# Attention scores from float32r high and low parts in one 54-row stack a head, with score units and query-major units alternating one by one on TensorE

## The chip, the cores and the metric

One core of one Trainium2 chip runs the whole program in one launch. The metric is the device time of one execution in microseconds (us). Below, PE is TensorE's matrix unit, DVE is VectorE, ACT is ScalarE, POOL is GpSimd and SP is SyncE, which issues most DMAs.

## The reference

The program is two layers over x of 4 x 1024 tokens and 256 features. Layer 0 adds a selective scan and a routed mixture of experts. Layer 1, where the change lies, adds attention and experts with a capacity:

```
xn = layernorm(x)
qkv = (xn @ Wqkv + bqkv).reshape(B, L, 3, 16, 16)        # 4 x 1024 tokens, 16 heads of 16
scores = einsum('bqhd,bkhd->bhqk', q, k) / sqrt(16)
scores = scores + slopes[h] * -abs(key - query)           # ALiBi
out = einsum('bhqk,bkhd->bqhd', softmax(scores), v) @ Wout + bout
x = x + out + capacity_experts(xn)
```

## The kernel before

The stages run one after another, each a block that ends in a barrier of all engines: layer 0 up to 909 us, `project_qk` (L1016), the capacity experts (L1623), `attention` (L1147) and `project_out` (L1503).

`project_qk` turns the 4096 tokens in 8 groups of 512 into q and k. PE makes 16 matmuls a group (L1072). DVE adds the bias and scales q (L1088), ACT cuts a bf16 high part (L1103), POOL the rest (L1117), ACT the middle part (L1105) and DVE the low part (L1094). SP stores each part as often as it stands in a stack, 12 stores of 256 KB a group in runs of 1 KB (L1058): 96 stores, 25.2 MB.

`attention` goes over 32 pairs of heads, each with 1024 queries and keys. For a pair it makes the scores twice.

- **Query-major units** (`first`, L1343) make 128 queries x 512 keys of both heads, to find each query's maximum. There are 16 a pair. The operands are bf16 stacks of 52 rows (3 parts of 16 rows and 4 bias rows), the one head on partitions 0 to 63 and the other on 64 to 127, so that their matmuls (L1351) run side by side on two halves of the array. The block on the diagonal is corrected by four small matmuls (L1358). DVE takes the maximum of two heads (L1467). Two units fit in PSUM, so unit u waits for the maximum of unit u-2 (`s1_read`).
- The maxima of a pair are negated, cut in two parts, transposed, and written by 8 small DMAs (L1244) as two more rows of the score stack.
- **Score units** (`second`, L1368) make 128 keys x 512 queries of one head, from bf16 stacks of 102 rows (6 parts), over the whole array: L1378 and L1386 left and right of the diagonal, L1382 for its correction. There are 32 a pair, four for each of 8 key blocks. ACT takes the exponential (L1441). Three PSUM banks hold them, so unit u waits for the exponential of unit u-3 (`score_free`).
- **Values** (`values`, L1390) multiply a key block's four probability tiles by v in float32 on four column tiles of the array (L1399). DVE copies the pair's sum out of PSUM (L1498).

The order on PE is written by hand in `both`. Of a key block these are: three score units, two query-major units of a later pair, the fourth score unit, and the values of the key block before. The query-major units run LEAD = 4 units ahead of the next pair. After the eighth key block the values of blocks 6 and 7 stand one behind the other, and the next pair's first score unit waits for that pair's maxima. Two sets of stacks are kept (RING = 2); SP loads a pair's with 15 DMAs and stores its result with 8.

Of the kernel before, what the change touches and what calls it, by code (L numbers as in the profile page):

```python
# [1015 lines left out]
def project_qk(nc, signals, X, xnT, w, q_dram, k_dram, start):  # L1016


# [4 lines left out]
    with phase(nc, signals) as stack:  # L1023
# [4 lines left out]
        full = [m.sb(f"qk_full{s}", [P, RT, N]) for s in range(2)]  # L1028
        rest = [m.sb(f"qk_rest{s}", [P, RT, N]) for s in range(2)]
        part = [m.sb(f"qk_part{s}", [P, 3, RT, N], BF16) for s in range(2)]  # L1030
        loaded = m.sem("qk_w_loaded")
        qk_done, full_ready, high_ready, rest_ready, mid_ready, low_ready = (
            m.sem("qk_done"), m.sem("qk_full_ready"), m.sem("qk_high_ready"), m.sem("qk_rest_ready"),
            m.sem("qk_mid_ready"), m.sem("qk_low_ready"))
# [3 lines left out]

        COPIES = [[(dram, tile, row) for dram, tile, rows in ((q_dram, 0, Q_PARTS), (k_dram, HC, K_PARTS))
                   for row in range(len(rows)) if rows[row] == part_no] for part_no in range(3)]  # L1040
        PER_STORE = 16 * (len(Q_PARTS) + len(K_PARTS))

        @block.sync
        def _(sp):
            sp.dma_start(wqk[:], w["qk"]).then_inc(loaded, 16)
            sp.dma_start(bqk[:], w["b_qk"]).then_inc(loaded, 16)
            sp.dma_start(q_unit[:], w["q_unit"]).then_inc(loaded, 16)
            start["load"](sp, 0)
            for s in range(2):
                sp.sem_inc(qk_stored[s], PER_STORE)  # L1050

            def store(g, s, turn):

                for part_no, ready, count in ((0, high_ready, g + 1), (1, mid_ready, g + 1), (2, low_ready, made(g))):
                    sp.wait_ge(ready, count)
                    for dram, tile, row in COPIES[part_no]:
                        dst = dram[bass.ds(turn * HEADS, HEADS), :, row, s * N:(s + 1) * N].rearrange("(c h) d t -> (h d) c t", c=HC)
                        sp.dma_start(dst, part[s][:, part_no, tile:tile + HC, :]).then_inc(qk_stored[s], 16)  # L1058

            by_twos(sp, GROUPS, store)  # L1060
            for s in range(2):
                sp.wait_ge(qk_stored[s], PER_STORE * (GROUPS // 2 + 1))

        @block.tensor
        def _(pe):
            pe.wait_ge(loaded, 48)

            def project(g, s, turn):
                pe.wait_ge(full_ready, reusable(g))
# [4 lines left out]
                last.then_inc(qk_done, 1)  # L1074

            by_twos(pe, GROUPS, project)

        @block.vector
        def _(dve):
            dve.wait_ge(loaded, 48)  # L1080
            dve.sem_inc(full_ready, 2)
            dve.sem_inc(low_ready, 2)

            def fill(g, s, turn):
                dve.wait_ge(qk_done, g + 1)
                dve.wait_ge(rest_ready, reusable(g))
                for r in range(RT):
                    last = nc.vector.tensor_scalar(full[s][:, r, :], ps[:, s * RT + r, :], bqk[:, r:r + 1],  # L1088
                                                   q_unit[:, 0:1] if r < HC else 1.0, ALU.add, ALU.mult)
                last.then_inc(full_ready, 1)  # L1090

            def low(g, s, turn):
                dve.wait_ge(mid_ready, g + 1)
                nc.vector.tensor_tensor(part[s][:, 2, :, :], rest[s][:], part[s][:, 1, :, :], ALU.subtract).then_inc(low_ready, 1)  # L1094

            software_pipelined(dve, GROUPS, fill, low)

        @block.scalar
        def _(act):
            def parts(g, s, turn):  # L1100
                act.wait_ge(full_ready, made(g))
                act.wait_ge(qk_stored[s], (turn + 1) * PER_STORE)
                nc.scalar.copy(part[s][:, 0, :, :], full[s][:]).then_inc(high_ready, 1)  # L1103
                act.wait_ge(rest_ready, made(g))
                nc.scalar.copy(part[s][:, 1, :, :], rest[s][:]).then_inc(mid_ready, 1)  # L1105

            by_twos(act, GROUPS, parts)

        @block.gpsimd
        def _(pool):  # L1110
            pool.sem_inc(rest_ready, 2)
            start["gather"](pool, 0)

            def rests(g, s, turn):
                pool.wait_ge(high_ready, g + 1)
                pool.wait_ge(low_ready, reusable(g))
                nc.gpsimd.tensor_tensor(rest[s][:], full[s][:], part[s][:, 0, :, :], ALU.subtract).then_inc(rest_ready, 1)  # L1117

            by_twos(pool, GROUPS, rests)

Q_PARTS = (0, 0, 1, 0, 2, 1)
K_PARTS = (0, 1, 0, 2, 0, 1)
PART_ROWS = HD * len(Q_PARTS)
FIRST_PARTS = 3
FIRST_PART_ROWS = HD * FIRST_PARTS

BIAS_ROWS, MAX_ROWS = 4, 2
SCORE_ROWS = PART_ROWS + BIAS_ROWS  # L1130
STACK = SCORE_ROWS + MAX_ROWS
FIRST_ROWS = FIRST_PART_ROWS + BIAS_ROWS
ROW_TILE = P // 2
SLOPES = HEADS // 2
# [3 lines left out]
assert PAIRS == NT and PAIRS % 2 == 0  # L1138
# [3 lines left out]
LEAD = 4  # L1142
# [4 lines left out]
def attention(nc, signals, X, v, q_dram, k_dram, o_dram, s_dram, route, y_dram, w, const):  # L1147

    RING = 2
    UNITS = 2 * QT  # L1150
    SCORES = 4 * QT
    with phase(nc, signals) as stack:
        m = stack.memory
        q3 = [m.sb(f"q_first{s}", [P, SEQ], BF16) for s in range(RING)]
        k3 = [m.sb(f"k_first{s}", [P, 2, SEQ], BF16) for s in range(RING)]
        qs = [[m.sb(f"q_stack{s}_{h}", [STACK, SEQ], BF16) for h in range(2)] for s in range(RING)]
        ks = [[m.sb(f"k_stack{s}_{h}", [STACK, 2, SEQ], BF16) for h in range(2)] for s in range(RING)]
        vs = [m.sb(f"v_stage{s}", [P, 2, QT, 2 * HD]) for s in range(RING)]
# [3 lines left out]
        neg = m.sb("neg_top", [P, 2, 2, QT], BF16)  # L1162
        negT = m.sb("neg_top_t", [P, 4 * QT], BF16)
        osb = [m.sb(f"o_stage{s}", [P, 512]) for s in range(RING)]
        fix_t = m.sb("fix_by_key", [P, SLOPES, P], BF16)
        tri_q = m.sb("tri_by_query", [P, 2, P], BF16)
        tri_k = [m.sb(f"tri_by_key{s}", [P, 2, P], BF16) for s in range(RING)]
        identb = m.sb("ident_bf", [P, P], BF16)
        first_tables_loaded, tables_loaded = m.sem("attn_first_tables_loaded"), m.sem("attn_tables_loaded")
        first_loaded, stack_loaded = m.sems("first_stack_loaded", RING), m.sems("stack_loaded", RING)  # L1170
        max_loaded = m.sems("max_loaded", RING)
# [5 lines left out]
        o_read, o_stored = m.sem("o_read"), m.sems("o_stored", RING)  # L1177

        ids = [[m.sb(f"moe_from{k}_{s}", [P, 1], I32) for s in range(RING)] for k in range(2)]
# [806 lines left out]
```

## Time and profile before

| | |
|---|---|
| median of 3 runs | 2091.96 us (2089.88 to 2095.32) |
| the profiled execution | 2090.55 us, its span 2088.7 us |
| granted TensorE clock, mean | 0.934 |
| PE busy | 1739.1 us, 83% |
| DVE, ACT, POOL busy | 1182.9, 837.0, 360.3 us |
| HBM read, written | 137.62 MB, 54.53 MB |

The profile gives, for each engine, the time in which at least one of its instructions was running. Since matmuls are pipelined, two that follow each other overlap in these records. What one costs is thus the distance from its start to the next start, which is shorter than its duration. A row of the timeline joins instructions of one line that follow one another (xN), and the bracket behind it says how long the engine was idle before and what released it.

### The profile page before, as it was taken

To read this page: it belongs to the slowest core of one execution; us is meant where nothing else is said; L and a number is where in the kernel's file an instruction comes from. 1 tells how busy PE (TensorE), PEld (TensorE's weight loads), DVE (VectorE), ACT (ScalarE), POOL (GpSimd) and SP (SyncE) were. 2 spreads that over 40 slices of the span, in tenths; PEclk is the share of its full clock that TensorE was granted. 3 is DMA by queue.
4 is the path that set the end of the run, shared out by engine and by line. 5 is a ranking of instruction groups with operands and counts; after the bars stand their busy time and mean duration, and the time that the engine had idled before them with its cause. 6 is when DMAs were issued, how large, how long until landed. Compare 5 with 4: busy or idle time off the path is not lost. (4 is left out here: it accounts for less than half of the span.)

```text
span 2088.7 us, 38275 instructions
## 1 busy us (share of the span) xinstructions
PE 1739.1 (83%) x10960; PEld 997.7 (48%) x10961; DVE 1182.9 (57%) x1733; ACT 837.0 (40%) x1599; POOL 360.3 (17%) x520
## 2 busy tenths in 40 slices
PE   4449899999997996656599499999999999999946
PEld 4326466666664886522599233333333333333315
DVE  4641222222223675655455478888788888888813
ACT  2212122222222332214344066666666666666630
POOL 0040211111113341024450101111111111111100
PEclk9999899999998998868799699999999999999978
DMA  4161111111112121139544323333343333333326
GB/s 150 35 208 47 33 45 45 45 45 45 45 45 83 41 63 53 53 119 341 174 144 135 99 59 89 95 95 93 84 97 100 95 94 95 89 89 89 76 55 207
DMA packets 146055, 192.96 MB, mean 92 GB/s; under 512 B 25153, under 2 KB 96705, under 8 KB 146017
## 3 DMA queue, kind: packets, MB, share of 16 engines
q1 hardware_dynamic: 135456, 163.63, 26.4%
q0 software_dynamic: 10560, 28.85, 5.4%
q8 instruction: 20, 0.33, 0.1%
q14 instruction: 19, 0.15, 0.0%
HBM read 137.62 MB, written 54.53 MB: 92 GB/s over the span
## 5 line engine op out<-in xcount | busy, mean ns | idle before, releaser
L1467 DVE TENSOR_REDUCE top<-ps_attn 128x2 f32<-128x1024 f32 x512 | 600.4, 1220 | 144.2 <-PE ps_attn L1351 68.5
L1441 ACT ACTIVATE prob<-ps_attn 128x512 f32<-128x512 f32 x1024 | 530.6, 603 | 330.8 <-PE ps_attn L1382 158.6
L1378 PE MATMUL ps_attn<-q_stack,k_stack 102*128 102x512 bf16 (+3 forms) x768 | 240.3, 348 | 58.7 <-DMA q_stack<-neg_top_t 51.2
L1399 PE MATMUL ps_attn<-prob,v_stage 128*32 128x512 f32 x2048 | 268.3, 607 | 0.0
L1351 PE MATMUL ps_attn<-k_first,q_first 52*128 52x512 bf16 (+3 forms) x1408 | 183.3, 337 | 29.2 <-DMA tri_by_key<-in_tri_by_key 15.0
L1386 PE MATMUL ps_attn<-q_stack,k_stack 102*128 102x512 bf16 (+3 forms) x640 | 188.6, 321 | 0.0
L1378 PEld LDWEIGHTS ps_attn<-q_stack,k_stack 102*128 102x128 bf16 x768 | 75.0, 98 | 211.9 <-issue 109.9
L999 DVE TENSOR_TENSOR hidden<-silu,ps_routed 128x512 f32<-128x512 f32 x72 | 49.5, 688 | 214.9 <-PE ps_routed L927 214.9
L927 PE MATMUL ps_routed<-wg,rows_t 128*128 x288 | 137.5, 600 | 1.2 <-ACT rows_t L966 0.7
L1297 POOL COPY v_stage<-v 128x128 f32 (+1 forms) x64 | 23.0, 386 | 668.6 <-PE ps_attn L1399 668.5
L936 PE MATMUL ps_routed<-wd,hidden_t 128*128 x576 | 136.2, 379 | 1.0 <-DVE hidden_t L1004 1.0
L927 PE MATMUL ps_routed<-wu,rows_t 128*128 x288 | 136.6, 597 | 0.0
L936 PEld LDWEIGHTS ps_routed<-wd,hidden_t 128*128 128x128 f32 x576 | 109.4, 190 | 46.3 <-issue 35.2
L1386 PEld LDWEIGHTS ps_attn<-q_stack,k_stack 102*128 102x128 bf16 x640 | 60.3, 100 | 123.4 <-ACT prob L1441 107.3
L1382 PE MATMUL ps_attn<-fix_by_key,ident_bf 128*128 (+1 forms) x512 | 116.0, 227 | 0.0
L1004 DVE COPY hidden_t<-ps_routed 128x512 f32<-128x512 f32 x72 | 49.8, 692 | 116.2 <-PE ps_routed L918 116.2
L976 ACT COPY y_rows<-ps_routed 128x256 f32<-128x256 f32 x72 | 26.8, 373 | 208.0 <-PE ps_routed L936 208.0
L1351 PEld LDWEIGHTS ps_attn<-k_first,q_first 52*128 52x128 bf16 x1408 | 52.5, 95 | 111.8 <-DVE top L1467 56.4
L971 ACT ACTIVATE silu<-ps_routed 128x512 f32<-128x512 f32 x72 | 43.0, 597 | 120.4 <-PE ps_routed L927 120.4
L927 PEld LDWEIGHTS ps_routed<-wu,rows_t 128*128 128x128 f32 x288 | 55.3, 192 | 70.0 <-issue 70.0
L895 POOL DMA_INDIRECT rows<-xn_rows_dram,row_tokens x72 | 70.3, 976 | 58.4 <-POOL row_tokens L892 58.4
L1399 PEld LDWEIGHTS ps_attn<-prob,v_stage 128*32 128x32 f32 x2048 | 43.4, 108 | 67.6 <-ACT prob L1441 45.2
(223 smaller groups left out, 2707.4 us busy)
## 6 DMA issues: line engine op xcount, KB each, us to landing
k_stack<-k_dram SPq DMA_DIRECT2D x64, 384.0 KB
q_dram<-qk_part SPq DMA_DIRECT2D x48, 256.0 KB, 3.1
k_dram<-qk_part SPq DMA_DIRECT2D x48, 256.0 KB, 3.2
k_first<-k_dram SPq DMA_DIRECT2D x128, 96.0 KB
q_stack<-q_dram SPq DMA_DIRECT2D x64, 192.0 KB
y_rows_dram<-y_rows SPq DMA_DIRECT2D x72, 128.0 KB, 1.7
xn_rows_dram<-xn_stage SPq DMA_DIRECT2D x64, 128.0 KB, 1.7
wi_raw<-in_wi SPq DMA_DIRECT2D x8, 1024.0 KB, 5.4
```

The lines of the kernel that those rows point to most:

```text
L895: nc.gpsimd.indirect_dma_start(xg[s][:], None, xn_dram, bass.IndirectOffsetOnAxis(ap=ids[s][:, 0:1], axis=0)).then_inc(gathered[s], 16)
L927: last = nc.tensor.matmul(ps[:, bank, :], xt[s][:, k, :], wt[:, bass.ds(e, 1), k, :], start=(k == 0), stop=(k == HC - 1))
L936: last = nc.tensor.matmul(ps_y, ht[s][:, c, :], wd[:, bass.ds(e, 1), c, :], start=(c == 0), stop=(c == IC - 1))
L999: nc.vector.tensor_tensor(h[s][:], sg[s][:], ps[:, 2 + s, :], ALU.mult).then_inc(h_ready, 1)
L1004: nc.vector.tensor_copy(ht[s][:], ps_ht[s]).then_inc(ht_ready, 1)
L1351: last = T.matmul(ps[:, 2 * half + h, a - half * 512:b - half * 512], q3[s][tile, qb * P:(qb + 1) * P], k3[s][tile, side, a:b], start=not ...
L1378: last = T.matmul(ps[:, bank, a - lo:512], ks[s][h][0:STACK, 0, keys], qs[s][h][0:STACK, a:hi], start=True, stop=True, skip_group_check=True)
L1382: last = T.matmul(ps[:, bank, cut - lo:cut - lo + P], identb[:], fix_t[:, bass.ds(slope_of(p), 1), :], start=False, stop=True, skip_group_ ...
L1386: last = T.matmul(ps[:, bank, 0:b - lo], ks[s][h][0:STACK, 1, keys], qs[s][h][0:STACK, lo:b], start=not opened, stop=True, skip_group_chec ...
L1399: last = T.matmul(ps[32 * c:32 * c + 32, 6, :], vs[s][:, h, kb, :], prob[kb % 2][:, c, :], start=(kb == 0), stop=(kb == QT - 1))
L1441: nc.scalar.activation(prob[kb % 2][:, c, :], ps[:, SCORE_BANKS[u % 3], :], ACT.Exp, scale=UNIT[c // 2]).then_inc(exp_ready, 1)
L1467: V.reduce_max(top[:, half, :, qb], ps[:, 2 * half:2 * half + 2, :], AX.X).then_inc(s1_read, 1)
```

## The change

In `project_qk` the parts are now float32r (a float32 rounded to fewer bits, which PE takes in a single pass). ACT reads PSUM, adds the bias and writes the high part, four times a group; DVE reads PSUM again and writes the low part, four times a group. The scale of q is folded into its weights and bias by two DVE operations ahead of the first matmul. POOL does nothing here any more. Each part is stored once: 4 stores of 512 KB a group in runs of 2 KB, 32 stores, 16.8 MB. A table of bias rows (100 x 1024) is loaded, rounded by ACT and stored to DRAM once. PE releases ACT after each two matmuls, not after 16.

In `attention` one stack a head of 54 rows (3 parts, 4 bias rows, 2 rows of maxima) serves both kinds of unit, and `second` makes both heads of a unit side by side, as `first` does. A key block has two such units instead of four. Each fills two of the three score banks, so it waits for the exponential of the first head of the unit before. The correction on the diagonal is four bf16 matmuls side by side (L1346) in the place of the full-array L1382. ACT waits once for two exponentials. LEAD is 8, RING is 4, a pair's stacks come by 13 loads four pairs ahead. The first key block of the next pair stands ahead of the last `values` of this one.

```diff
-                nc.scalar.copy(part[s][:, 0, :, :], full[s][:]).then_inc(high_ready, 1)
+                    nc.scalar.activation(part[s][:, 0, r, :], ps[:, s * RT + r, :], ACT.Identity, bias=bqk[:, r:r + 1]).then_inc(high_ready, 1)
...
-                nc.vector.tensor_tensor(part[s][:, 2, :, :], rest[s][:], part[s][:, 1, :, :], ALU.subtract).then_inc(low_ready, 1)
+                    nc.vector.scalar_tensor_tensor(part[s][:, 1, r, :], ps[:, s * RT + r, :], bqk[:, r:r + 1], part[s][:, 0, r, :],
+                                                   ALU.add, ALU.subtract).then_inc(low_ready, 1)
...
-                nc.gpsimd.tensor_tensor(rest[s][:], full[s][:], part[s][:, 0, :, :], ALU.subtract).then_inc(rest_ready, 1)
...
-LEAD = 4
+LEAD = 8
...
-            def second(p, s, kb, h, half):
-
-                u = (kb * 2 + h) * 2 + half
-                bank = SCORE_BANKS[u % 3]
-                pe.wait_ge(exp_ready, score_free(p, u))
...
+            def second(p, s, kb, half):
+
+                u = (kb * 2 + half) * 2
+                banks = [SCORE_BANKS[(u + h) % 3] for h in range(2)]
+                pe.wait_ge(exp_ready, score_free(p, u + 1))
+                for n, (side, a, b) in enumerate(second_ranges(kb, half)):
+                    for h in range(2):
+                        tile = head_rows(h)
+                        last = T.matmul(ps[:, banks[h], a - half * 512:b - half * 512], ks[s][tile, side, kb * P:(kb + 1) * P].bitcast(F22),
+                                        qs[s][tile, a:b].bitcast(F22), start=n == 0, stop=True, skip_group_check=True)
...
-                for kb in range(QT):
-                    for n, (h, half) in enumerate(((0, 0), (0, 1), (1, 0), (1, 1))):
-                        second(p, s, kb, h, half)
-                        if n == 2:
-                            for d, u in ahead[kb * 2:kb * 2 + 2]:
...
-                    if kb > 0:
-                        values(p, s, kb - 1)
-                values(p, s, QT - 1)
+                second(p, s, kb, 0)
+                for d, u in ahead(kb, more)[0:1]:
+                    query_unit(d, u)
+                second(p, s, kb, 1)
+                for d, u in ahead(kb, more)[1:2]:
+                    query_unit(d, u)
+
+            def body(p, s, turn, more=2):
+
+                for kb in range(1, QT):
+                    scores(p, s, turn, kb, more)
+                    values(p, s, kb - 1)
+                if more:
+                    scores(p + 1, (s + 1) % RING, turn + (s + 1) // RING, 0, 2 if more == 2 and not isinstance(p, int) else more - 1)
+                values(p, s, QT - 1)
...
-                        act.wait_ge(s2_done, p * SCORES + u + 1)
+                        if c % 2 == 0:
+                            act.wait_ge(s2_done, (p * SCORES + u) // 2 + 1)
```

PE inside a pair, one key block, before. In these rows k_first and q_first are the query-major stacks, q_stack and k_stack the score stacks, and the tables tri and fix hold the diagonal's correction.

```order
L1378 MATMUL ps_attn<-q_stack_0,k_stack_0 128x256
L1382 MATMUL ps_attn<-fix_by_key,ident_bf 128x128
L1386 MATMUL ps_attn<-q_stack_0,k_stack_0 128x256
L1372 REGISTER_ALU
L1378 MATMUL ps_attn<-q_stack_0,k_stack_0 128x512
L1372 REGISTER_ALU
L1378 MATMUL ps_attn<-q_stack_1,k_stack_1 128x256
L1382 MATMUL ps_attn<-fix_by_key,ident_bf 128x128
L1386 MATMUL ps_attn<-q_stack_1,k_stack_1 128x256
L1346 REGISTER_ALU
L1351 MATMUL ps_attn<-k_first,q_first 128x512 x2
```

Another query-major unit, the fourth score unit and the values follow there. The same key block now, up to its values:

```order
L1340 MATMUL ps_attn<-q_stack,k_stack 128x256 x4
L1346 MATMUL ps_attn<-tri_by_query,tri_by_key 128x128 x4
L1313 REGISTER_ALU
L1317 MATMUL ps_attn<-k_stack,q_stack 128x512 x2
L1336 REGISTER_ALU
L1340 MATMUL ps_attn<-q_stack,k_stack 128x512 x2
L1313 REGISTER_ALU
L1317 MATMUL ps_attn<-k_stack,q_stack 128x384 x2
L1317 MATMUL ps_attn<-k_stack,q_stack 128x128 x2
L1323 MATMUL ps_attn<-tri_by_key,tri_by_query 128x128 x4
L1352 ISA
L1359 MATMUL ps_attn<-prob,v_stage 32x512 x4
```

Four score units of one head have become two of both heads (x2 and x4 are the heads side by side), and a query-major unit stands behind each.

PE where a pair ends, before: the values of key blocks 6 and 7, then the next pair's first score units.

```order
L1392 ISA
L1399 MATMUL ps_attn<-prob,v_stage 32x512 x4
L1392 ISA
L1399 MATMUL ps_attn<-prob,v_stage 32x512 x4
L1372 ISA
L1378 MATMUL ps_attn<-q_stack_0,k_stack_0 128x512
```

And now, from the values of key block 6 on:

```order
L1359 MATMUL ps_attn<-prob,v_stage 32x512 x4
L1366 ISA
L1336 ISA
L1340 MATMUL ps_attn<-q_stack,k_stack 128x512 x2
L1346 MATMUL ps_attn<-tri_by_query,tri_by_key 128x128 x4
L1313 REGISTER_ALU
L1317 MATMUL ps_attn<-k_stack,q_stack 128x512 x2
L1336 REGISTER_ALU
L1340 MATMUL ps_attn<-q_stack,k_stack 128x512 x2
```

The wait for the maxima (L1366) has the values of block 6 before it and those of block 7 after it, with four units between.

## Rows read from the trace of the kernel before

**Rows 1.** The page: busy time, and two of its groups (busy, mean ns | idle before, releaser).
```profile
PE 1739.1 (83%) x10960; PEld 997.7 (48%) x10961; DVE 1182.9 (57%) x1733; ACT 837.0 (40%) x1599; POOL 360.3 (17%) x520
...
L1467 DVE TENSOR_REDUCE top<-ps_attn 128x2 f32<-128x1024 f32 x512 | 600.4, 1220 | 144.2 <-PE ps_attn L1351 68.5
L1441 ACT ACTIVATE prob<-ps_attn 128x512 f32<-128x512 f32 x1024 | 530.6, 603 | 330.8 <-PE ps_attn L1382 158.6
```
**Rows 2.** Windows: length, then busy per engine, granted clock, DMA share, GB/s.
```profile
940.00:960.00 20.00, 20.00 (x48) 8.78 (x47) 11.15 (x13) 9.57 (x6) 10.12 (x3) 1.00 1.01 341
...
1500.00:1600.00 100.00, 91.96 (x799) 34.85 (x794) 83.32 (x92) 65.46 (x128) 11.89 (x24) 1.00 0.39 93
```
**Rows 3.** Copies of pairs' sums out of PSUM: ns min/median/max, first and last start.
```profile
L1498 DVE COPY o_stage<-ps_attn x32: 681/684/692, 1227.5 to 2013.5; 128x512 f32<-128x512 f32 x32
```
**Rows 4.** Timeline of PE inside a pair: start, us, instructions [idle before, releaser].
```profile
1514.37 1.06 PE L1399 MATMUL ps_attn<-prob,v_stage 128*32 128x512 f32 x8
1515.37 0.28 PE L1378 MATMUL ps_attn<-q_stack,k_stack 102*128 102x256 bf16 x1
...
1516.25 0.61 PE L1351 MATMUL ps_attn<-k_first,q_first 52*128 52x512 bf16 x6
1516.69 0.28 PE L1358 MATMUL ps_attn<-tri_by_key,tri_by_query 64*128 64x128 bf16 x4
1516.90 0.39 PE L1378 MATMUL ps_attn<-q_stack,k_stack 102*128 102x512 bf16 x1
1517.22 0.64 PE L1399 MATMUL ps_attn<-prob,v_stage 128*32 128x512 f32 x4
```
**Rows 5.** Timeline where a pair ends, all engines.
```profile
1505.50 1.58 ACT L1441 ACTIVATE prob<-ps_attn 128x512 f32<-128x512 f32 x3
1505.51 3.22 SPq L1244 DMA_DIRECT2D q_stack<-neg_top_t  x5
...
1506.37 1.92 PE L1399 MATMUL ps_attn<-prob,v_stage 128*32 128x512 f32 x16
1507.13 0.26 PEld L1399 LDWEIGHTS ps_attn<-prob,v_stage 128*32 128x32 f32 x8 [0.60 <-ACT prob L1441]
...
1509.88 0.39 PE L1378 MATMUL ps_attn<-q_stack,k_stack 102*128 102x512 bf16 x1 [1.59 <-DMA q_stack<-neg_top_t]
```
**Rows 6.** Matmuls of `project_qk`: ns min/median/max, first and last start.
```profile
L1072 PE MATMUL ps_qk<-xn_t,w_qk x128: 592/592/1214, 914.8 to 971.6; 128*128 x128
```
**Rows 7.** Timeline of SP where `project_qk` ends and the next stage starts.
```profile
1002.62 0.68 SPq L1058 DMA_DIRECT2D k_dram<-qk_part  x1
1006.28 0.36 SPq L1811 DMA_DIRECT2D b_out<-in_b_out  x1
```
**Rows 8.** Groups by line: ACT's function over a 128x512 PSUM bank, in layer 0.
```profile
L626 ACT ACTIVATE gelu_z<-ps_scan,b_z 128x512 f32<-128x512 f32 x16 | 10.1, 684 | 14.0 <-PE ps_scan L591 13.9
```
**Rows 9.** Timeline of PE, float32r matmuls of layer 0's shared expert, after a wait.
```profile
676.00 0.73 PE L714 MATMUL ps_shared<-x_shared_high,wg_shared_high 128*128 128x512 f32 x2 [4.01 <-DVE x_shared_low L800]
676.56 0.78 PE L714 MATMUL ps_shared<-x_shared_low,wg_shared_high 128*128 128x512 f32 x2
```
**Rows 10.** The same, in an unbroken stretch.
```profile
730.02 0.62 PE L714 MATMUL ps_shared<-x_shared_high,wu_shared_low 128*128 128x512 f32 x2
730.47 0.61 PE L714 MATMUL ps_shared<-x_shared_high,wg_shared_high 128*128 128x512 f32 x2
```
**Rows 11.** Timeline inside a pair: a bf16 weight load, its matmuls, the exponential behind.
```profile
1518.21 0.10 PEld L1378 LDWEIGHTS ps_attn<-q_stack,k_stack 102*128 102x128 bf16 x1 [0.84 <-ACT prob L1441]
1518.22 0.23 PE L1378 MATMUL ps_attn<-q_stack,k_stack 102*128 102x128 bf16 x1
...
1518.35 0.33 PE L1386 MATMUL ps_attn<-q_stack,k_stack 102*128 102x384 bf16 x1
...
1518.79 1.08 ACT L1441 ACTIVATE prob<-ps_attn 128x512 f32<-128x512 f32 x2 [0.79 <-PE ps_attn L1386]
```
**Rows 12.** Windows again (columns as in rows 2): the first pair's query-major units alone.
```profile
1175.00:1200.00 25.00, 14.11 (x96) 4.89 (x96) 23.43 (x24) 0.00 (x0) 0.00 (x0) 0.50 0.56 139
```

More of the change, by code:

```diff
@@ L1027, in project_qk @@
         q_unit = m.sb("q_unit", [P, 1])
[L1028 to L1034, printed above, removed]
+        q_unit_row = m.sb("q_unit_row", [P, D])
+        part = [m.sb(f"qk_part{s}", [P, 2, RT, N], F22) for s in range(2)]
+        bias_rows = m.sb("bias_rows", list(w["bias_rows"].shape))
+        bias_cut = m.sb("bias_rows_cut", list(w["bias_rows"].shape), F22)
+        bias_loaded, bias_ready, bias_stored = m.sem("bias_rows_loaded"), m.sem("bias_rows_ready"), m.sem("bias_rows_stored")
+        loaded, scaled = m.sem("qk_w_loaded"), m.sem("qk_w_scaled")
+        qk_done, high_ready, low_ready = m.sem("qk_done"), m.sem("qk_high_ready"), m.sem("qk_low_ready")
         qk_stored = m.sems("qk_stored", 2)
@@ L1073, in project, with _, high @@
                                                 start=(k == 0), stop=(k == HC - 1))
-                last.then_inc(qk_done, 1)
+                    last.then_inc(qk_done, 1)
             by_twos(pe, GROUPS, project)
+        @block.scalar
+        def _(act):
+            act.wait_ge(scaled, 2)
+            def high(g, s, turn):
+                act.wait_ge(qk_stored[s], (turn + 1) * PER_STORE)
+                for r in range(RT):
+                    act.wait_ge(qk_done, g * RT + r + 1)
+                    nc.scalar.activation(part[s][:, 0, r, :], ps[:, s * RT + r, :], ACT.Identity, bias=bqk[:, r:r + 1]).then_inc(high_ready, 1)
+            by_twos(act, GROUPS, high)
+            act.wait_ge(bias_loaded, 16)
+            nc.scalar.copy(bias_cut[:], bias_rows[:]).then_inc(bias_ready, 1)
@@ L1092, in low @@
-            def low(g, s, turn):
-                dve.wait_ge(mid_ready, g + 1)
-                nc.vector.tensor_tensor(part[s][:, 2, :, :], rest[s][:], part[s][:, 1, :, :], ALU.subtract).then_inc(low_ready, 1)
[L1096 to L1102, printed above, removed]
-                nc.scalar.copy(part[s][:, 0, :, :], full[s][:]).then_inc(high_ready, 1)
-                act.wait_ge(rest_ready, made(g))
-                nc.scalar.copy(part[s][:, 1, :, :], rest[s][:]).then_inc(mid_ready, 1)
-            by_twos(act, GROUPS, parts)
+            dve.wait_ge(loaded, 16 * 4)
@@ L1196, in over_pairs, with ahead, head_rows @@
                 for s in range(RING):
-                    body(j * RING + s, s, j, 2)
+                    body(j * RING + s, s, j)
             for s in range(RING):
                 body(PAIRS - RING + s, s, PAIRS // RING - 1, RING - 1 - s)
+        def ahead(kb, more):
+            at = [(1, u) for u in range(LEAD, UNITS)] + [(2, u) for u in range(LEAD)]
+            return [(d, u) for d, u in at[2 * kb:2 * kb + 2] if d <= more]
         def slope_of(p):
             return p % SLOPES
+        def head_rows(h, first=0, count=STACK):
+            return slice(h * ROW_TILE + first, h * ROW_TILE + first + count)
@@ L1267, in _ @@
-            load_first(2, 0)
-            def body(p, s, first_ahead, stack_ahead, more):
+                        sp.dma_start(o_dram[bass.ds(p * 2 * HD + h * HD, HD), cols], osb[s % 2][at:at + HD, :]).then_inc(o_stored[s % 2], 16)
+                        sp.dma_start(s_dram[bass.ds(p * 2 + h, 1), cols], osb[s % 2][at + HD:at + HD + 1, :]).then_inc(o_stored[s % 2], 16)
+            for s in range(2):
+                sp.sem_inc(o_stored[s], STORES)
+            for p in range(RING):
+                load(p, p)
+                if p == 1:
+                    maxima(0, 0)
```

334 lines of the change are left out of this document (145 added, 189 removed).

## The prediction

> **What bounds the kernel now.** I read the page first, for the shares: PE is the busiest engine with 83% [rows 1], but a share over many stages tells little, so I went to windows of the two stages that change. In `project_qk` the DMA engines are full, 341 GB/s at a share of 1.01 [rows 2]. PE's last matmul there starts at 971.6 us [rows 6], yet SP is still issuing stores at 1002.62, and the next stage starts at 1006.28 [rows 7]. That stage is bound by its stores, for 34 us with PE idle. In attention the window shows PE busy 92 of 100 us, DVE 83, ACT 65 and the DMA engines at 0.39 [rows 2]. The copies of 32 pairs give the pace: (2013.5 - 1227.5) / 31 = 25.35 us a pair [rows 3].
>
> Next the timeline of a pair, for what PE's time is made of. From one `values` to the next is 1517.22 - 1514.37 = 2.85 us [rows 4], and 8 x 2.85 = 22.8. The rest of the 25.35 lies at the pair's end: there two `values` follow each other, PE then stands idle 1.59 us until the DMAs of the maxima land [rows 5], and one `values` more (0.87, below) makes 22.8 + 0.87 + 1.59 = 25.3. So PE works almost without a pause inside a pair, and waits once between two pairs.
>
> Prices on PE, from starts. Two query-major units of two heads with 512 columns each take 1516.69 - 1516.25 = 0.44, 0.22 a unit [rows 4]: the second head costs nothing. Four triangles and a change from half the array's rows to all of it take 0.21 [rows 4]; with triangles side by side at 0.11, the change is 0.10. A score unit and the change to column tiles take 1517.22 - 1516.90 = 0.32 [rows 4], again 0.22 and 0.10. `values` and the change back take 1.00 [rows 4]. Sixteen of its matmuls last 1.92 where eight last 1.06 [rows 4, 5], so `values` is 0.87 and the change back 0.12.
>
> **The change, part by part. `project_qk`.** The stores fall from 25.2 MB to 16.8 MB, plus 0.4 MB of bias rows, and 2 MB of the next stage's weights also come in here. 19.2 MB at 341 GB/s [rows 2] is 56 us. PE needs 971.6 + 0.6 - 914.8 = 57.4 us [rows 6]. The two are level, so the stage ends soon after PE. PE starts some 0.7 us later, behind the two small DVE operations, and ends at 973. Then come ACT's last high part, 0.68 [rows 8], DVE's low part over as many elements, about 0.7 as well, the last two stores and the bias rows' (0.68 an issue), and what lies between the last issue and the next stage, 1006.28 - 1003.30 = 3.0 [rows 7]. That is 973 + 0.7 + 0.7 + 2 + 3 = 979 to 981, and I take 981: **-25 us**. ACT and DVE have 4 x 0.7 = 2.8 us of work in a group of 57.4 / 8 = 7.2 us and stay hidden; POOL's part vanishes, and nobody waited for it. The bounds are -31 (nothing but PE and the landing) and -10 (if stores in 2 KB runs gain nothing in rate and start late).
>
> **Inside a pair.** PE's work shrinks. Score units need half the streams: 4 x 0.22 becomes 2 x 0.23, where 0.23 is a float32r stream (two take 0.45 [rows 10]). Two of four changes of shape go, since score and query-major units now have the same one, 0.2. But PE does not set the pace any more. With two banks a unit and three banks in all, a second score unit cannot start until the first one's first exponential is read. So the chain of one key block goes, from the second score unit's start: its weight load 0.10 and stream 0.23; the query-major unit 0.23, and its triangles in half of the key blocks, 0.06 on the mean; change and `values` 0.10 + 0.87; change back 0.12, load 0.10, first score unit 0.23; one of the two score units has triangles, 0.11; from the last column's start to its end 0.17 (a lone matmul lasts 0.39 [rows 4], and 0.22 of it is the stream); ACT starts 0.11 after the end (1518.79 against 1518.35 + 0.33 [rows 11]); one exponential 0.60 [rows 1]; and 0.05 back to PE (1507.13 against 1505.50 + 1.58 [rows 5]). The sum is 3.08, against 2.85. The other query-major unit lies beside the exponential. PE would idle some 0.6 us in each key block, released by ACT.
>
> Two terms are bounded rather than read. **The exposed float32r load**: a bf16 load costs about nothing, the matmul starts 0.01 behind it [rows 11]; after a wait a pair of float32r matmuls takes 676.56 - 676.00 = 0.56 [rows 9] where it takes 0.45 in a stretch [rows 10], so 0.11 is lost. Here loads have 54 rows and not 128, and both score units follow a wait or `values`. I take 0.10 since rows 9 are of the same type of number; the ends are 0 and 0.2 (both heads' loads in turn). **Two float32r heads side by side**: taken as free, like bf16 heads [rows 4]; the other end is twice the stream.
>
> Where the pair ends, 1.59 us of idle time go: `values` of block 7 now stands behind the next pair's first key block, and the maxima are asked for eight units earlier, two to a key block. What is late next there is SP: thirteen loads and eight stores stand ahead of the maxima, and at 0.6 to 0.65 an issue (3.22 for five [rows 5]) they take a half of a pair's time. Four key blocks are 12 us, so I cost this at nothing. DVE's sixteen maxima, 1.2 each [rows 1], are 20 of 25 us and also beside the chain. The chain gives 8 x 3.08 = 24.6, plus about 0.5, an estimate, for the wait of block 0's `values` on DVE's copy, which takes 0.68 [rows 3] and partly lies beside other work: 25.1 a pair, **-0.2 on each of 29 intervals, -6**. The last two pairs have no query-major units in 4 and 8 key blocks, where 0.29 leaves the chain: 12 x 0.29 = 3.5, some 4 us together. The start gains nothing: all 16 query-major units of pair 0 and now 8, not 4, of pair 1 run ahead at DVE's pace, 4 x 1.2 = 5 more, and two loads of the ring stand before them, 2 more: +7. Attention as a whole: -6 - 4 + 7 = **-3**.
>
> The sum is -25 - 3 = -28 on the profiled execution's 2090.55, so 2062.5. The median of the runs is 1.4 above that execution, which makes **2064**.
>
> **The rivals.** *The loads are hidden.* Then 2 x 0.10 falls out of each of 256 key blocks, -54 us, and the time is 2010. For it: bf16 loads cost nothing at the same places [rows 11]. Against it: rows 9 show the loss for this number format. The Trainium skill has a rule on this side, in "TensorE: Matmul & The Clock Gate", section "Architectural detail: the array is 16× 32×32, not 1× 128×128": a matmul may begin before its weights are all in, and PE may pull a load ahead of matmuls in flight. By it the sum would be 2010; the trace agrees on the early start (0.01 after the load [rows 11]), but rows 9 lose 0.11 all the same.
>
> *The two heads do not run side by side in float32r*, and the kernel gets slower. The place is the chain inside a pair, where two score units and one query-major unit count. If only the loads go in turn, another 2 x 0.10 in 256 key blocks adds 54: 2118. If the streams do too, 3 x 0.23 adds 177: 2241. It decides from 0.11 us a key block on, where the 28 us are used up. For it: no row shows this format on half the array's rows. Against it: in bf16 the second head is free [rows 4].
>
> *The clock falls.* In the first pair's query-major units PE is busy 14 of 25 us and is granted 0.50, the lower of its levels; at 92 of 100 it gets 1.00 [rows 2, 12]. With 0.6 us idle in 3.1 the change lies between these. If one stretch of a pair's eight key blocks in each pair runs at 1.2 GHz for a few units, some 0.7 us more a pair is +21: 2085; all the time it would be hundreds. I think it holds, since the pauses are short and evenly spread.
>
> That the alternation does not take place can be excluded: the order on PE is written by hand.
>
> **How the numbers follow.** The forecast has 0.52, hidden loads 0.18, no side by side 0.17, the clock 0.08, and 0.05 is left for what I don't see, the maxima's DMAs late above all. The forecast's own range is 2035 to 2092: +-0.1 us a key block is +-26. The whole range takes in the hidden loads and loads in turn, **2000 to 2130**, and leaves out streams in turn. A measurement of this kernel tells about 0.3%, 6 us, from no change. Faster: 0.42 of the forecast, 0.18 hidden, 0.02 other, 0.62. Same: 0.05 + 0.03 clock + 0.01, 0.09. Slower: 0.05 + 0.17 + 0.05 + 0.02, 0.29.
>
> **What would show it.** Right: `project_qk` ends near 981 and its PE windows are full to the end; `values` follow each other at 3.1 us; before each second score unit PE is idle 0.6 us, released by the exponential; float32r loads of both heads start together; no idle time is released by the maxima's DMAs; the granted clock stays at 1.00. Wrong: a key block at 2.9 or less with no loss after loads; matmuls of the two heads that start 0.2 apart; clock at 0.5 within attention; or a stage before attention that still ends behind its DMAs.

## The result, and the profile after

The changed kernel is slower: 2113.15 us median of 14 runs (2107.1 to 2117.92) against 2094.35 of the kernel before on the same chips (2086.47 to 2106.91), a ratio of 1.0095 with a 95% interval of 1.0077 to 1.0113. The profiled span is 2110.4 us, 21.7 more than before.

The page after, busy time, two of its groups and one line on the DMA queues (packets, MB, share):

```profile
PE 1705.2 (81%) x11472; PEld 1041.1 (49%) x11473; DVE 1181.8 (56%) x1727; ACT 854.9 (41%) x1616; POOL 318.6 (15%) x512
...
q8 instruction: 81, 1.33, 0.3%
...
L1410 ACT ACTIVATE prob<-ps_attn 128x512 f32<-128x512 f32 x1024 | 555.9, 595 | 352.4 <-PE ps_attn L1346 245.4
L1340 PE MATMUL ps_attn<-q_stack,k_stack 54*128 54x512 f32 (+3 forms) x1408 | 264.3, 417 | 125.7 <-ACT prob L1410 112.8
```

PE now waits 112.8 us for exponentials ahead of its score units; before, its largest wait was for the maxima, 51.2 us. The queue that carries instructions moves 81 packets of 16 KB, where the page before has 20 (0.33 MB).

Where the 21.7 us come from is read off a few starts. PE's matmuls in `project_qk`, answering to [rows 6], and its end and the start of the next stage on SP, answering to [rows 7]:

```profile
L1072 PE MATMUL ps_qk<-xn_t,w_qk x128: 592/592/1217, 913.5 to 971.1; 128*128 x128
```
```profile
975.89 1.06 SPq L1059 DMA_DIRECT2D bias_rows_dram<-bias_rows_cut  x1
982.38 0.38 SPq L1787 DMA_DIRECT2D b_out<-in_b_out  x1
```

That stage ends 1006.28 - 982.38 = 23.9 us earlier. The start of attention by its first instruction (ns, first and last start), before and after:

```profile
L1291 POOL MEMSET v_stage<- x2: 522/524/525, 1164.8 to 1165.3; 128x512 f32 x2
```
```profile
L1252 POOL MEMSET v_stage<- x2: 521/522/524, 1141.4 to 1141.8; 128x512 f32 x2
```

and the copies of the pairs' sums after, answering to [rows 3]:

```profile
L1474 DVE COPY o_stage<-ps_attn x32: 678/680/692, 1232.6 to 2036.9; 128x512 f32<-128x512 f32 x32
```

From the start of the stage to the first copy it is 91.2 us now and 1227.5 - 1164.8 = 62.7 before: **+28.5**. From the first copy to the last it is 804.3 against 786.0: **+18.3**. The stages between and behind change by -1.2 (159.0 for 158.5, and 73.5 for 75.2). Sum: -23.9 + 28.5 + 18.3 - 1.2 = 21.7.

Inside a pair, the timeline of PE, answering to [rows 4], and the same stretch of ACT:

```profile
1221.67 1.06 PE L1359 MATMUL ps_attn<-prob,v_stage 128*32 128x512 f32 x8
1222.66 0.50 PE L1340 MATMUL ps_attn<-q_stack,k_stack 54*128 54x512 f32 x2
1223.00 0.40 PE L1317 MATMUL ps_attn<-k_stack,q_stack 52*128 52x384 f32 x4
1223.24 0.29 PE L1323 MATMUL ps_attn<-tri_by_key,tri_by_query 64*128 64x128 bf16 x4
1223.93 0.50 PE L1340 MATMUL ps_attn<-q_stack,k_stack 54*128 54x256 f32 x4 [0.40 <-ACT prob L1410]
1224.28 0.29 PE L1346 MATMUL ps_attn<-tri_by_query,tri_by_key 64*128 64x128 bf16 x4
1224.38 0.48 PE L1317 MATMUL ps_attn<-k_stack,q_stack 52*128 52x512 f32 x2
1224.79 0.64 PE L1359 MATMUL ps_attn<-prob,v_stage 128*32 128x512 f32 x4
```
```profile
1223.29 1.08 ACT L1410 ACTIVATE prob<-ps_attn 128x512 f32<-128x512 f32 x2 [0.71 <-PE ps_attn L1340]
```

From `values` to `values` it is 3.12 us. The first score unit (1222.66) to its exponential (1223.29) is 0.63, from there to the second score unit 0.64, and that one waits 0.40 with PE idle. A score unit of 512 columns takes 0.34 to the next unit (1222.66 to 1223.00), 0.11 more than a stream in [rows 10]: the float32r load shows. Behind it, the 512 columns of the query-major unit take 0.24 to its triangles (1223.00 to 1223.24), with their load done beside the score unit. Both heads' matmuls count once: in the trace they start 3 ns apart and run side by side. Eight key blocks take 3.11 to 3.25 us each, a pair 25.4.

But six pairs take 29.0 to 30.4. They stand four apart, where PE's loop jumps back:

```profile
1307.68 1.06 PE L1359 MATMUL ps_attn<-prob,v_stage 128*32 128x512 f32 x8
1310.80 0.50 PE L1340 MATMUL ps_attn<-q_stack,k_stack 54*128 54x384 f32 x4 [2.06 <-issue]
...
1313.59 1.93 PE L1359 MATMUL ps_attn<-prob,v_stage 128*32 128x512 f32 x8
```

Behind the last `values` of the loop's body PE stands for 2.06 us by "issue", that is for nothing that the waits show, and then works with the clock at its lower level (`values` lasts 1.93, not 1.06). The window behind the jump, with the columns of [rows 2], the granted clock third from the end:

```profile
1312.20:1315.40 3.20, 3.20 (x18) 1.20 (x18) 2.01 (x2) 1.51 (x3) 0.81 (x1) 0.50 1.06 158
```

The six cost 24.6 us together over the usual 25.38 each; the two longest, of over 30 us, are those where the clock stays low longest. The packets of instructions fit in time: in the trace one starts at 1308.2 and one at 1311.4, on either side of this start at 1310.8, and such a couple, 3.4 to 3.9 us apart, stands at each of the other five jumps. In the kernel before none starts between 1246 and 1971 us.

The start of attention after, on SP and PE:

```profile
1151.21 0.35 SPq L1210 DMA_DIRECT2D tri_by_key<-in_tri_by_key  x1
...
1167.29 0.90 PE L1317 MATMUL ps_attn<-k_stack,q_stack 52*128 52x128 f32 x4 [30.33 <-DMA tri_by_key<-in_tri_by_key]
...
1215.71 0.56 PE L1317 MATMUL ps_attn<-k_stack,q_stack 52*128 52x128 f32 x4 [2.55 <-DMA tri_by_key<-in_tri_by_key]
```

Pair 0's loads are all issued at 1151.6 and in use only at 1167.3, 25.9 us behind the stage's start; before it was 10.6, from this row:

```profile
1175.43 0.61 PE L1351 MATMUL ps_attn<-k_first,q_first 52*128 52x128 bf16 x4 [15.02 <-DMA tri_by_key<-in_tri_by_key]
```

Another 13 us go between there and the first copy. The clock stays at its lower level until 1209.7, 42 us behind the first unit (before, until 1205.9, 30 us behind it); at 1215.71 PE waits for the loads of pair 2, and the clock falls once more, from 1216.6 to 1220.0. The first four key blocks take 4.3 to 5.7 us.

### The profile page after: what moved, and what is told of

It reads as the page before. It is cut to its first block and busy times, and to the rows that moved or that the text cites. A ratio compares the mean times of both kernels' runs of the same rounds, so it can differ in the third digit from the quotient of the medians.

```text
span 2110.4 us, 37778 instructions
## 1 busy us (share of the span) xinstructions
PE 1705.2 (81%) x11472; PEld 1041.1 (49%) x11473; DVE 1181.8 (56%) x1727; ACT 854.9 (41%) x1616; POOL 318.6 (15%) x512
## 5 line engine op out<-in xcount | busy, mean ns | idle before, releaser
L1436 DVE TENSOR_REDUCE top<-ps_attn 128x2 f32<-128x1024 f32 x512 | 619.9, 1223 | 171.3 <-PE ps_attn L1323 86.0
L1410 ACT ACTIVATE prob<-ps_attn 128x512 f32<-128x512 f32 x1024 | 555.9, 595 | 352.4 <-PE ps_attn L1346 245.4
L1340 PE MATMUL ps_attn<-q_stack,k_stack 54*128 54x512 f32 (+3 forms) x1408 | 264.3, 417 | 125.7 <-ACT prob L1410 112.8
L1340 PEld LDWEIGHTS ps_attn<-q_stack,k_stack 54*128 54x128 f32 x1408 | 119.7, 188 | 412.0 <-ACT prob L1410 375.8
L1317 PE MATMUL ps_attn<-k_stack,q_stack 52*128 52x512 f32 (+3 forms) x1408 | 241.3, 384 | 39.7 <-DMA tri_by_key<-in_tri_by_key 32.9
L1317 PEld LDWEIGHTS ps_attn<-k_stack,q_stack 52*128 52x128 f32 x1408 | 140.0, 197 | 57.0 <-DMA tri_by_key<-in_tri_by_key 30.5
L1258 POOL COPY v_stage<-v 128x128 f32 (+1 forms) x64 | 16.8, 289 | 730.3 <-PE ps_attn L1359 729.5
L1323 PE MATMUL ps_attn<-tri_by_key,tri_by_query 64*128 64x128 bf16 x1024 | 76.6, 230 | 0.0
L1346 PE MATMUL ps_attn<-tri_by_query,tri_by_key 64*128 64x128 bf16 x1024 | 75.0, 225 | 0.0
L288 PE MATMUL ps_route<-ident,xn_stage 128*128 128x128 f32 x128 | 34.2, 369 | 48.8 <-DVE xn_stage L392 48.4
L927 PEld LDWEIGHTS ps_routed<-wg,rows_t 128*128 128x128 f32 x288 | 49.6, 192 | 36.5 <-issue 36.5
```

Of the source, the lines that this page charges most:

```text
L927: last = nc.tensor.matmul(ps[:, bank, :], xt[s][:, k, :], wt[:, bass.ds(e, 1), k, :], start=(k == 0), stop=(k == HC - 1))
L1317: last = T.matmul(ps[:, 2 * half + h, a - half * 512:b - half * 512], qs[s][tile, qb * P:(qb + 1) * P].bitcast(F22), ks[s][tile, side, a:b ...
L1323: last = T.matmul(ps[:, 2 * half + h, qb % 4 * P:qb % 4 * P + P], tri_q[tile, part_no, :], tri_k[s][tile, part_no, :], start=False, stop=T ...
L1340: last = T.matmul(ps[:, banks[h], a - half * 512:b - half * 512], ks[s][tile, side, kb * P:(kb + 1) * P].bitcast(F22), qs[s][tile, a:b].bi ...
L1346: last = T.matmul(ps[:, banks[h], kb % 4 * P:kb % 4 * P + P], tri_k[s][tile, part_no, :], tri_q[tile, part_no, :], start=False, stop=True, ...
L1410: nc.scalar.activation(prob[kb % 2][:, c, :], ps[:, SCORE_BANKS[u % 3], :], ACT.Exp, scale=UNIT[c % 2]).then_inc(exp_ready, 1)
```

## The experiments

All ratios are to the kernel before on the same chip; the changed kernel has 1.0095.

**1. PE's loop of four pairs in the kernel before** (e1_before_loop4).

```diff
-            over_pairs(pe, both)
+            with pe.Fori(0, PAIRS // 4 - 1) as j:
+                for n in range(4):
+                    both(j * 4 + n, n % RING, j * 2 + n // RING, 2)
...
```

> The kernel before, with one edit: PE's loop over pairs has four pairs in its body instead of two; what is computed, waited for and loaded stays. In the changed kernel every fourth pair takes 29.0 to 30.4 us where the others take 25.4, at the place where PE's loop jumps back, and the trace shows 81 instruction packets where the kernel before has 20. Theory code (the body of four pairs is fetched again at each jump, and PE waits for it): seven jumps of some 2.7 us of wait and 1 us of lower clock behind it, so 19 to 27 us slower than the kernel before, and some 60 instruction packets more. Theory data (what is late at every fourth pair is a stack of the ring of four): no change, 0 us, within 6.

Measured: 2101.91, ratio 1.0057 (1.0037 to 1.0077), slower by 12 us where 19 to 27 were expected. Instruction packets, and PE at the first jump:

```profile
q8 instruction: 80, 1.31, 0.2%
```
```profile
1305.35 0.60 PE L1378 MATMUL ps_attn<-q_stack,k_stack 102*128 102x512 bf16 x1 [3.54 <-issue]
```

The same 60 packets more and the same idle time "issue" come with nothing but a longer loop body, and every fourth pair takes 26.5 to 30.4 us. There are six jumps, not the seven that I wrote. The cost is smaller than in the changed kernel: here 2.95 to 3.54 us stand where some 1.6 stood anyway [rows 5].

**2. No loop on PE in the changed kernel** (e2_after_straight).

```diff
-            over_pairs(pe, body)
+            for p in range(PAIRS):
+                body(p, p % RING, p // RING, min(3, PAIRS - 1 - p))
```

> The changed kernel, with PE's 32 pairs written out one after another, without a loop. Theory code: the seven long pairs vanish, since nothing jumps back, if instructions that are fetched straight ahead arrive in time: 25 us less than the changed kernel, about 2086, a little faster than the kernel before. Theory data: the long pairs stay, no change.

Measured: 2086.08, ratio 0.9977 (0.9958 to 0.9997), as expected. All long pairs are gone: behind the first, each pair takes 25.45 to 25.54, until the last ones with less work. The theory on code holds from both sides; the ring's data are not late.

**3. Both query-major units between the score units** (e3_after_ffs).

```diff
-                for d, u in ahead(kb, more)[0:1]:
+                for d, u in ahead(kb, more):
                     query_unit(d, u)
                 second(p, s, kb, 1)
-                for d, u in ahead(kb, more)[1:2]:
-                    query_unit(d, u)
```

> The changed kernel, with the alternation undone in one way: score unit, two query-major units, score unit, values. My theory of the chain: from the first score unit to the second the exponential has to pass, 0.34 + 0.17 + 0.11 + 0.60 + 0.05 = 1.27 us, and two query-major units (0.76) now lie in it; from the second to the next first one only values and its two changes of shape, 1.09 behind 0.34, which is more than the exponential needs. A key block is then 1.27 + 1.43 = 2.70 us instead of 3.12, a pair about 22, and the whole some 100 us less than the changed kernel, about 2010; DVE's maxima (16 x 1.14 a pair and 2.5 of other work, 21 us) are the next bound. Rival (PE's own work or DVE sets the pace of 25.4 us a pair): less than 20 us of change.

Measured: 2045.58, ratio 0.9779 (0.9744 to 0.9814); a key block takes 2.83, a pair 23.0 to 23.6 away from the jumps. Its timeline of PE:

```profile
1411.71 1.06 PE L1359 MATMUL ps_attn<-prob,v_stage 128*32 128x512 f32 x8
1412.71 0.50 PE L1340 MATMUL ps_attn<-q_stack,k_stack 54*128 54x512 f32 x2
1413.04 0.40 PE L1317 MATMUL ps_attn<-k_stack,q_stack 52*128 52x512 f32 x2
1413.28 0.29 PE L1323 MATMUL ps_attn<-tri_by_key,tri_by_query 64*128 64x128 bf16 x4
1413.38 0.47 PE L1317 MATMUL ps_attn<-k_stack,q_stack 52*128 52x512 f32 x2
1413.97 0.55 PE L1340 MATMUL ps_attn<-q_stack,k_stack 54*128 54x128 f32 x4
1414.37 0.29 PE L1346 MATMUL ps_attn<-tri_by_query,tri_by_key 64*128 64x128 bf16 x4
1414.58 0.64 PE L1359 MATMUL ps_attn<-prob,v_stage 128*32 128x512 f32 x4
```

From score unit to score unit it is 1.26, as expected, with two query-major units in it and no pause of PE that the view lists. The rest of the key block was 0.1 too short in my sum, which left out the triangles: 0.61 from the second score unit to `values`, not 0.44. The gain is two thirds of what I expected; the theory of the chain stands, its rival (under 20 us) falls.

**4. Pair 0's loads alone first** (e4_after_hold).

```diff
                 load(p, p)
+                if p == 0:
+                    sp.wait_ge(stack_loaded[0], STACK_LOADS)
```

> The changed kernel, with SP waiting until all stacks of pair 0 have landed before it issues the loads of pair 1. In the changed kernel 12 of pair 0's 13 loads have landed by 1158.5 us and the last at 1166.8, while pair 1's are under way; the first query-major unit starts at 1167.3. Theory shared (pair 1's loads take the DMA engines from pair 0's last one): the first unit starts 6 to 8 us earlier, and the whole is some 6 us faster. Theory own size (pair 0's loads need that long by themselves): no change, or up to 5 us slower since pair 1 comes later.

Measured: 2107.71, ratio 1.0075 (1.0049 to 1.01): 4 us less than the changed kernel, but the two intervals overlap, so a gain in the whole time is not shown. The trace shows the first unit 20.6 us behind the stage's start (1164.51 - 1143.9) and not 25.9: 5.3 us earlier, where 6 to 8 were expected. So pair 1's loads took part of the delay; of the 15.3 us by which the first unit came later than before, 10 are left.

**5. The three edits together** (e5_best): no loop, the order of experiment 3 (score unit, two query-major units, score unit), and this load order:

```diff
+                if p == 0:
+                    sp.wait_ge(stack_loaded[0], STACK_LOADS)
-                if p == 1:
+                if p == 2:
                     maxima(0, 0)
```

> Three edits of the changed kernel together: no loop on PE, both query-major units between the two score units, and the first loads ordered anew (pair 0's alone first, then pairs 1 and 2, then the maxima of pair 0, then pair 3). If the causes found are separate, their gains add up: the order alone made 2045.6, the loop's jumps still cost seven times 2.2 to 4.8 us in that run, 24 us together, and the start gives 5 us or so: about 2016. If the code's fetches or DVE's maxima set a new bound at this pace, more than 2025.

Measured: 2014.08, ratio 0.9632 (0.9614 to 0.965), against about 2016 expected. The gains add up. But its new load order has a price at the start, a wait of 5.8 us for pair 0's maxima, which now stand behind the loads of pair 2 (in all, times, longest):

```profile
PE ps_attn L1342 <- DMA q_stack<-neg_top_t: 9.6, 11, 5.8
```

**6. Score units together, then query-major units** (e6_after_ssff), no loop on PE.

```diff
                 second(p, s, kb, 0)
-                for d, u in ahead(kb, more)[0:1]:
-                    query_unit(d, u)
                 second(p, s, kb, 1)
-                for d, u in ahead(kb, more)[1:2]:
+                for d, u in ahead(kb, more):
                     query_unit(d, u)
...
```

> The changed kernel without a loop on PE, and with the alternation undone the other way: both score units, then both query-major units, then values. This is measured against the kernel without a loop (2086.1, 25.45 us a pair). Theory chain: nothing covers the first exponential now, so from the first score unit to the second 1.27 us pass, and from there to the next first one 0.34 + 0.8 + 1.09 = 2.2: 3.5 us a key block, 28 a pair, some 80 us slower, about 2165. Rival (PE's work sets the pace, the order is indifferent): within 10 us of 2086.

Measured: 2163.87, ratio 1.0344 (1.0323 to 1.0365). A pair takes 28.1; both are as the theory of the chain said. Between the two score units PE now waits twice as long as in the changed kernel:

```profile
1480.62 0.50 PE L1340 MATMUL ps_attn<-q_stack,k_stack 54*128 54x384 f32 x4
1480.96 0.29 PE L1346 MATMUL ps_attn<-tri_by_query,tri_by_key 64*128 64x128 bf16 x4
1482.02 0.50 PE L1340 MATMUL ps_attn<-q_stack,k_stack 54*128 54x512 f32 x2 [0.77 <-ACT prob L1409]
1482.35 0.64 PE L1317 MATMUL ps_attn<-k_stack,q_stack 52*128 52x512 f32 x6
1482.83 0.29 PE L1323 MATMUL ps_attn<-tri_by_key,tri_by_query 64*128 64x128 bf16 x4
```

With the new stacks the alternation is thus worth some 77 us against this order, and costs 60 to 70 against the order of experiment 3. The rows also show what a unit costs behind another unit: the score unit behind the wait takes 0.33 to the next start, but the two query-major units behind it take 0.48 together (1482.35 to 1482.83), 0.24 each. Their loads are hidden.

**7. k's two parts by one DMA into 32 partitions** (e7_after_wide).

```diff
-                    for n, part_no in enumerate((0, 1, 0)):
-                        sp.dma_start(ks[s][head_rows(h, n * HD, HD), :, :], both_sides(k_dram[part_no, bh])).then_inc(stack_loaded[s], 16)
+                    for side in range(2):
+                        sp.dma_start(ks[s][head_rows(h, 0, 2 * HD), side, :], k_dram[:, bh].rearrange("a o d t -> a (o d) t")).then_inc(stack_loaded[s], 16)
+                    sp.dma_start(ks[s][head_rows(h, 2 * HD, HD), :, :], both_sides(k_dram[0, bh])).then_inc(stack_loaded[s], 16)
```

> The changed kernel with pair 1 held as in e4_after_hold, and with the two parts of k that lie in successive rows loaded by one DMA into 32 partitions, once for each side, instead of two DMAs into 16 partitions with both sides; as many bytes, as many DMAs, and packets of 4 KB as before. In the changed kernel such packets take 350 to 370 ns in the middle (159 when alone), where the kernel before had 2 KB packets of 98 to 125 ns to 48 or 96 partitions a DMA. Theory partitions (16 DMA engines write to the same 16 partitions and get in each other's way): the packets of these DMAs fall towards 200 ns, and the first query-major unit starts 2 to 4 us earlier than with e4_after_hold, where it is 20.6 us behind the start of the stage. Theory source (reads of the same rows, or the size of the packets): no change. The whole time changes by less than 4 us either way.

Measured: 2229.68, ratio 1.0657 (1.0633 to 1.0682), which neither theory foresaw. The median packet of 4 KB did fall, to 162 ns (360 in the changed kernel), but the first unit starts 25.8 us behind the stage's start, and PE waits for maxima (in all, times, longest):

```profile
PE ps_attn L1343 <- DMA q_stack<-neg_top_t: 68.2, 23, 5.8
```

The waits are not all: a pair takes some 30 us, and behind each such wait the clock falls. Two windows show the start, with little but pair 0's loads under way, and the steady part (granted clock, DMA share and GB/s last):

```profile
1152.00:1163.00 11.00, 0.00 (x0) 0.00 (x0) 0.00 (x0) 0.00 (x0) 0.00 (x0) 0.50 0.13 50
...
1500.00:1600.00 100.00, 81.36 (x676) 36.24 (x674) 67.51 (x72) 54.29 (x100) 8.19 (x18) 0.85 0.21 56
```

Packets are quick and the load as a whole is slow: for 11 us the DMA share is 0.13, which is two of the 16 engines. So the quick packets say nothing on the theory of partitions: they ran nearly alone. The small DMAs of the maxima come late behind such loads. The source of the edited loads has the shape 2 x 16 rows. The changed kernel has one of this shape too, q's high part, which is written twice, and in e5_best, where pair 0's loads are alone too, the last 5 us look the same:

```profile
1152.00:1157.00 5.00, 0.00 (x0) 0.00 (x0) 0.00 (x0) 0.00 (x0) 0.00 (x0) 0.50 0.14 47
```

**8. q's high part by two DMAs** (e8_best_q), on top of e5_best.

```diff
-        STACK_LOADS = 16 * 13
+        STACK_LOADS = 16 * 15
...
-                    sp.dma_start(qs[s][head_rows(h, 0, 2 * HD), :], q_dram[0, bh].to_broadcast([2, HD, SEQ])).then_inc(stack_loaded[s], 16)
+                    for n in range(2):
+                        sp.dma_start(qs[s][head_rows(h, n * HD, HD), :], q_dram[0, bh].rearrange("o d t -> (o d) t")).then_inc(stack_loaded[s], 16)
```

> The kernel e5_best with one edit: the high part of q, which one DMA writes twice (a source of 2 x 16 rows), comes by two DMAs of 16 rows each. In e5_best the first query-major unit starts 20.6 us behind the start of the stage, although most of pair 0's loads have landed 16 us behind it; in e7_after_wide, where k came by sources of 2 x 16 rows too, everything was later. Theory spread (a DMA whose source has an outer dimension of 2 is carried by few of the 16 DMA engines, and is the last to land): the first unit starts 3 to 6 us earlier, and the whole is 3 to 8 us faster, about 2009. Theory bytes (pair 0's 1.3 MB need this time however they are cut): no change within 2 us.

Measured: 2001.97, ratio 0.9568 (0.9518 to 0.9617), the fastest of all: 12 us less than e5_best, where 3 to 8 were expected. Its first unit starts 1157.44 - 1141.1 = 16.3 us behind the stage's start, 4.3 earlier, as the theory of spread said. The first copy comes 11 us earlier behind the stage's start (1215.9 - 1141.1 = 74.8 for 85.8), since the wait for pair 0's maxima of experiment 5 is gone too, in the same order of loads, which I had not counted:

```profile
L1476 DVE COPY o_stage<-ps_attn x32: 678/679/692, 1215.9 to 1926.9; 128x512 f32<-128x512 f32 x32
```

In the last 4.4 us before the first unit the DMA share is now 0.62, not 0.14:

```profile
1153.00:1157.40 4.40, 0.00 (x0) 0.00 (x0) 0.00 (x0) 0.00 (x0) 0.00 (x0) 0.50 0.62 99
```

The theory of few engines holds. The Trainium skill states it: "DMA: Bandwidth & Descriptors", section "Rules for kernel authors", says that a transfer whose outermost dimension has fewer than 16 entries is confined to at most as many engines. The runs agree, in both directions: two entries, and a DMA share of 0.13 to 0.14, two engines of 16.

**9. No loop on PE in the kernel before** (e9_before_straight), the edit of experiment 2.

> The kernel before, with PE's 32 pairs written out without a loop, as e2_after_straight does it for the changed kernel. Theory code (a body of two pairs stays where it is and costs nothing at its jump, a body of four is fetched again): no change, within 6 us of the kernel before. Rival (a loop on PE costs something at each jump, whatever its size, and registers that count pairs cost something all along): 10 us or more faster.

Measured: 2081.81, ratio 0.9946 (0.9914 to 0.9978). By the medians it is 8 us less, by the ratio 11, and the interval takes in both expectations, so the runs do not decide. The trace has 781.2 us from first to last copy instead of 786.0. A pair takes 25.05 where 25.11 to 25.25 was the rule, and fewer pairs begin at the lower clock. So a body of two pairs is not free either, but a turn of it costs some 0.2 us in the trace, not the 3.6 to 5.0 by which the six pairs are longer. Of experiment 2's gain some microseconds may be of this kind.

## Why the prediction was wrong

**`project_qk`, -25: right, with two errors that partly cancel.** It was -23.9. PE's last matmul ends at 971.7, not 973, and from the last issue to the next stage it is 5.4 us (975.89 + 1.06 to 982.38), not 3.0.

**The key block, 3.08: right in its mechanism and nearly in its size.** It is 3.11 to 3.25, with PE idle 0.4 us ahead of the second score unit, released by the exponential; I had said 0.6, counted from the end of the triangles' stream, and counted so it is 1223.93 - 1223.24 - 0.11 = 0.58. The load that I took at 0.10 is 0.11 on both score units, which follow `values` or a wait, and the heads do run side by side, so the rivals "hidden" and "no side by side" both fall. (Their 54 us for 2 x 0.10 in 256 key blocks should have read 51.) A pair came to 25.4, not 25.1: -0.2 became 0. The last four intervals gained 5.6, where 4 was said. Without the jumps, the pairs are thus within a few microseconds of the sum.

**The pairs' loop: not in the sum at all.** This step failed. I read the change from two pairs to four in the loop's body (RING = 4) as one of buffers and loads, never as one of code, and so put it at nothing. It is +24.6 us in six places. Experiment 1 shows it by making the loop's body longer and nothing else, experiment 2 by taking the loop away. Nothing in the trace before could price it; but the order on PE showed a body twice as long, and "a body that is fetched anew" was not on my list of unknowns.

**"The start gains nothing: +7": the second step that failed, a term mis-sized: +28.5.** I counted DVE's maxima and SP's issues, and left the first wait as it was before. But the first unit now needs the whole stack of 54 rows, 1.3 MB a pair, where before the small stacks of 52 bf16 rows came first and the score stacks hid behind the units (q_first and k_first against q_stack and k_stack). Of the 15.3 us by which the first unit came later, 5.3 go when pair 1's loads are held back (experiment 4) and 4.3 when the DMA with a source of 2 x 16 rows is split (experiment 8); what makes the other 5.7 was not tried. Experiment 8 has the first copy 74.8 us behind the stage's start, not 91.2; some 2 of the 16.4 less belong to its order of units, an estimate from 8 key blocks of 2.83 for 3.12, and the rest goes with the order and form of the loads. It is still 12.1 above the kernel before: these 5.7, and 6.4 that are near the 7 I had. The chance of 0.05 for DMAs that come late was put on the maxima, for which the changed kernel never waits, and not on the first loads.

**The clock: right inside a pair, wrong at its edges.** It stays at its upper level in steady pairs with PE idle 0.4 us in 3.1 (in experiment 2 the granted clock is 1.00 from 1215 to 2013 us). But it falls behind each stall at a jump and behind the wait for pair 2's loads, and at the start it stays down into the second key block.

Attention was to change by -3 and changed by 28.5 + 18.3 = +46.8. Without the jumps, and with the start at its +7 (21.5 less than measured), the whole would have come out 4 us from the forecast: 21.7 - 24.6 - 21.5 is -24, against -28.

## What to carry to other kernels

Before an unrolled loop body grows, look at the instruction packets of the profile and at idle time "issue" where the loop jumps back; straight code was the cheaper form here. When two stacks are merged into one, ask what the first unit of the stage waits for now, and price that load with its shape, not only with its bytes. And where two units share three banks, draw the chain unit, exponential, next unit first: what lies between two such units decides, and an even alternation left 0.4 us a key block open that both query-major units together fill.

## What the runs showed of the hardware

- A loop body on PE of four pairs is fetched again at every turn, some 60 packets of 16 KB more in the whole run, with 2.0 to 3.5 us of idle time at a jump; a body of two pairs is not (20 packets). Straight code of 32 pairs is fetched too (68 packets in experiment 2), without a stall.
- A float32r unit of 512 columns costs 0.34 us with its load where it follows `values` or a wait, and 0.24 where it follows another unit (experiment 6); a bf16 unit costs 0.22 [rows 4]. The Trainium skill's rule that a matmul can begin before its weights are in ("TensorE: Matmul & The Clock Gate", section "Architectural detail: the array is 16× 32×32, not 1× 128×128") holds as far as the start goes: in experiment 3 a matmul starts 0.01 us behind its load (1412.70 and 1412.71). The time is lost there all the same, since the next unit starts 0.33 later (1413.04) and not 0.23. For that next unit, whose load starts at 1412.81, it is not lost.
- A DMA whose source is 2 x 16 rows keeps two of the 16 DMA engines busy: a DMA share of 0.13 to 0.14 and some 50 GB/s while it is alone (experiments 5 and 7). Split in two DMAs of 16 rows, the same bytes had a share of 0.62 in the last stretch of that load (experiment 8).
- Packets of 4 KB take 360 ns in the middle of the changed kernel's attention (1250 to 1900 us), 156 at best, and 162 in experiment 7, where few engines are at work at a time. Why they are slow otherwise was not tried.
